# A graph layer and an expert layer on one Trainium2 core: the graph stage in six steps

## The chip, the cores and the metric

One core of a Trainium2 chip runs the whole program. The metric is device time of one execution in microseconds; lower is better. The kernel has an engine for matrix products (TensorE, PE), three for elementwise work (VectorE or DVE, ScalarE or ACT, GpSimd or POOL) and SyncE (SP), whose queue issues most of the DMAs.

## The reference

128 graphs of 128 nodes with 128 features, float32. A graph layer, then a mixture of 8 experts of which each node uses the best two; both add to x. `_layernorm` normalises over the features.

```python
degree = jnp.sum(adj_matrix, axis=-1)
d_inv_sqrt = jnp.power(degree, -0.5)
norm_adj = adj_matrix * d_inv_sqrt[:, :, None] * d_inv_sqrt[:, None, :]
transformed = jnp.einsum('bnf,of->bno', node_features, W) + b
output = jax.nn.relu(jnp.einsum('bnm,bmo->bno', norm_adj, transformed))
...
logits = xt @ Wr + br
probs = jax.nn.softmax(logits, axis=-1)
top_p, top_idx = jax.lax.top_k(probs, 2)
weights = top_p / top_p.sum(axis=-1, keepdims=True)
xn = (xt - mu) * jax.lax.rsqrt(var + LN_EPS)
xe = xn[None, :, :] * ln_g[:, None, :] + ln_b[:, None, :]
h = jax.nn.gelu(jnp.einsum('end,edh->enh', xe, W1) + b1[:, None, :], approximate=False)
y = jnp.einsum('enh,ehd->end', h, W2) + b2[:, None, :]
...
x = x + _L0_gnn_ref(_layernorm(x, axis=-1), adj, L0_gnn_W, L0_gnn_b)
x = x + _L0_ffn_ref(_layernorm(x, axis=-1), L0_ffn_Wr, ...)
```

## The kernel before

All order is written by hand: each engine has its own program, and semaphores (`x_ld`, `x1_ok` and so on) tie them. There are three stages.

**Graph stage.** Four graphs are a unit (`GPU`), 32 units in all. The helper `steps` runs a software pipeline: in step t an engine does stage s of unit t - s. Rings of six buffers (`RING_A`) hold x_in, adj_in and pair_rows. Step by step for one unit: SP loads x_in and adj_in (L340, L343); VectorE takes the statistics of x (L876), the degrees (L886) and z (L902, L903); GpSimd raises z to the power -0.5 (L465); TensorE transposes adj (L683), ScalarE copies it out (L575); VectorE makes the scales dinv, xs, nms (L913 to L931); ScalarE scales the rows into xd (L568, one activation a graph); TensorE multiplies (L701), ScalarE copies aggT (L588), TensorE multiplies by the weights (L692), ScalarE applies ReLU (L581). GpSimd adds x_in and relu into the second half of pair_rows (L455), which is the residual row; `x1_ok` tells it. Then the second normalisation: statistics of that row (L880, L892), z with the second epsilon (L898, L906), the same power instruction for both normalisations (16 columns), rt, nm2 and ratio (L922 to L935), and the normalised row into the first half of pair_rows, two graphs on VectorE (L939) and two on ScalarE (L594). TensorE transposes it (L718), ScalarE copies xnT (L602), TensorE makes the logits with a padded router weight (L709), VectorE scales them (L946). SP stores both halves of each row to token_rows (L348), after `xn_ok` and `xn_act_ok`, in the same step as the next loads: the queue takes x_in, adj_in and the store in order. A unit takes nine steps from load to logits.

GpSimd writes constant tables in `constants()` (L414 to L445), called once at its step 4, ahead of the sum of unit 0.

**Weights.** From step 34 on, TensorE and ScalarE fold the layer-norm scales into the expert weights and split them into two float16 parts: `products(e)` on TensorE (L734 to L741), `halves(k)` on ScalarE (L614 to L620), `low_of_w1(e)` on VectorE (L957). The 4 MB come in four loads (L360, L362) from step 30 on. `low_biases` on VectorE (L963, L965) and `small_biases` on ScalarE (L557 to L560) do the same for the biases.

**Router and lists.** VectorE finds the best two experts of all tokens (L987 to L1001) on tiles of 1024 elements, makes the number of the pair (28 pairs), a one-hot table (L1015), slots and finally the list of tokens by pair (up to L1109). A gather needs the list and the late store of the two weights of each token (`wab`, L370).

**Tile stage.** 155 tiles of 128 tokens that share a pair of experts: GpSimd gathers rows (L499), TensorE transposes the normalised half (`turn`, L825), ScalarE and VectorE split it in two float16 parts xh and xl (L652, L1118), TensorE makes both layers in split products (L818), ScalarE applies GELU twice (L660, L662), VectorE takes the low part (L1141) and combines (L1125, L1129), GpSimd scatters (L507).

## Time and profile before

| | us |
|---|---|
| median of 3 runs (lowest to highest) | 742.82 (742.48 to 745.39) |
| the profiled execution | 743.53 |
| its span, first to last instruction | 741.8 |

| engine | busy us | share |
|---|---|---|
| PE | 643.7 | 87% |
| DVE | 533.5 | 72% |
| ACT | 548.8 | 74% |
| POOL | 484.3 | 65% |

Shares are averages over stages: the tile stage, from 280 us on, has TensorE busy without a gap; ahead of it no engine is. A timeline row gives start, duration, the line and the operation, and how many instructions are merged; durations of neighbours overlap a little, so a pace is the difference of two starts. The chain of work that ended last is followed back from the last instruction to what released it.

### The profile page before, as it was taken

To read this page: it belongs to the slowest core of one execution; us is meant where nothing else is said; L and a number is where in the kernel's file an instruction comes from. 1 tells how busy PE (TensorE), PEld (TensorE's weight loads), DVE (VectorE), ACT (ScalarE), POOL (GpSimd) and SP (SyncE) were. 2 spreads that over 40 slices of the span, in tenths; PEclk is the share of its full clock that TensorE was granted. 3 is DMA by queue.
4 is the path that set the end of the run, shared out by engine and by line. 5 is a ranking of instruction groups with operands and counts; after the bars stand their busy time and mean duration, and the time that the engine had idled before them with its cause. 6 is when DMAs were issued, how large, how long until landed. Compare 5 with 4: busy or idle time off the path is not lost.

```text
span 741.8 us, 24854 instructions
## 1 busy us (share of the span) xinstructions
PE 643.7 (87%) x9162; PEld 603.2 (81%) x9162; DVE 533.5 (72%) x1721; ACT 548.8 (74%) x1011; POOL 484.3 (65%) x433
## 2 busy tenths in 40 slices
PE   3448677776977678999999999999999999999996
PEld 2448667775632447999999999999999999999996
DVE  6188879995668996766767767667677676676774
ACT  4589989996840776777777777777777777777773
POOL 8988778886502015767767677677676776776753
PEclk9769999998995658999999999999999999999999
DMA  6047667777800902222222222222222222223310
GB/s 177 0 124 211 189 184 214 215 227 229 254 28 2 7 8 78 70 65 73 69 70 70 66 71 70 63 69 70 70 69 64 73 69 67 70 70 68 62 32 1
DMA packets 82350, 68.37 MB, mean 92 GB/s; under 512 B 23824, under 2 KB 73126, under 8 KB 82246
## 3 DMA queue, kind: packets, MB, share of 16 engines
q1 hardware_dynamic: 69202, 37.89, 21.8%
q0 software_dynamic: 12400, 28.90, 14.3%
q8 instruction: 74, 1.21, 0.7%
q14 instruction: 30, 0.25, 0.1%
q10 hardware_dynamic: 644, 0.12, 0.1%
HBM read 41.57 MB, written 27.07 MB: 93 GB/s over the span
## 4 chain that ended last, share of the span: by engine, by line
PE 70%; ACT 8%; DMA 7%; DVE 5%; issue 4%; POOL 4%; SPq 1%; POOLq 0%; ACTq 0%; DVEq 0%
PE banks L818 58%; DMA adj_in<-in_adj 6%; PE banks L787 3%; ACT xd L568 3%; PE banks L825 2%; ACT pair_rows L594 2%; ACT relu L581 2%; PE banks L692 1%; PE banks L701 1%; PE banks L683 1%; PE banks L709 1%; PE banks L752 1%; PE banks L740 1%; ACT aggT L588 1%; PE banks L734 1%
## 5 line engine op out<-in xcount | busy, mean ns | idle before, releaser
L1141 DVE TENSOR_TENSOR hid_l<-banks,hid_h 128x1024 f16<-128x1024 f32 x155 | 189.8, 1225 | 132.6 <-ACT banks L662 132.6
L818 PE MATMUL banks<-xh,wts 128*128 128x128 f16 x2480 | 234.3, 220 | 1.9 <-DVE xl L1118 1.9
L660 ACT ACTIVATE hid_h<-banks 128x1024 f16<-128x1024 f32 x155 | 158.9, 1025 | 103.3 <-PE banks L818 103.3
L818 PE MATMUL banks<-wts,hid_h 128*128 x2480 | 233.0, 219 | 0.0
L818 PE MATMUL banks<-wts,hid_l 128*128 x1240 | 223.7, 219 | 0.0
L507 POOL DMA_INDIRECT out<-result,list_i x155 | 157.2, 1014 | 98.9 <-DVE result L1129 98.6
L818 PE MATMUL banks<-xl,wts 128*128 128x128 f16 x1240 | 216.8, 220 | 0.0
L499 POOL DMA_INDIRECT tile_row<-token_rows,list_i x155 | 159.5, 1029 | 83.7 <-issue 83.7
L818 PEld LDWEIGHTS banks<-xh,wts 128*128 x2480 | 197.8, 98 | 2.3 <-DVE xl L1118 2.3
L818 PEld LDWEIGHTS banks<-wts,hid_h 128*128 128x128 f16 x2480 | 190.6, 98 | 1.8
L662 ACT ACTIVATE banks<-banks 128x1024 f32<-128x1024 f32 x155 | 156.2, 1008 | 4.9
L818 PEld LDWEIGHTS banks<-xl,wts 128*128 x1240 | 121.7, 98 | 0.1
L818 PEld LDWEIGHTS banks<-wts,hid_l 128*128 128x128 f16 x1240 | 121.4, 98 | 0.0
L465 POOL TENSOR_TENSOR y<-z,neg_half 128x16 f32<-128x16 f32 (+1 forms) x37 | 95.3, 2575 | 36.1 <-DVE z L906 33.9
L818 PE MATMUL banks<-wts,ones 128*128 x310 | 67.9, 219 | 1.2 <-DVE result L1129 1.2
L683 PE MATMUL banks<-ident,adj_in 128*128 128x128 f32 x128 | 23.4, 315 | 41.8 <-DMA adj_in<-in_adj 41.8
L1129 DVE SCALAR_TENSOR_TENSOR result<-banks,tile_row,part 128x128 f32<-128x128 f32 x155 | 54.4, 351 | 5.4
L683 PEld LDWEIGHTS banks<-ident,adj_in 128*128 128x128 f32 x128 | 16.4, 159 | 47.2 <-DMA adj_in<-in_adj 26.2
L1125 DVE SCALAR_TENSOR_TENSOR part<-banks,tile_row 128x128 f32<-128x128 f32 x155 | 53.1, 343 | 1.2 <-PE banks L818 1.2
L568 ACT ACTIVATE xd<-x_in,nms,xs 128x128 f32<-128x128 f32 x128 | 53.2, 512 | 0.0
L701 PE MATMUL banks<-adjT,xd 128*128 128x128 f32 x256 | 40.0, 305 | 11.7 <-ACT xd L568 11.6
L825 PE MATMUL banks<-ident,tile_row 128*128 128x128 f32 x155 | 43.9, 283 | 5.8 <-DMA tile_row<-token_rows,list_i 5.8
(195 smaller groups left out, 955.3 us busy)
## 6 DMA issues: line engine op xcount, KB each, us to landing
token_rows<-pair_rows SPq DMA_DIRECT2D x32, 512.0 KB, 3.9
x_in<-in_x SPq DMA_DIRECT2D x32, 256.0 KB, 3.7
adj_in<-in_adj SPq DMA_DIRECT2D x32, 256.0 KB, 4.1
tile_row<-token_rows,list_i POOLq DMA_INDIRECT x155, 2.9
out<-result,list_i POOLq DMA_INDIRECT x155, 2.3
w_f<-in_w SPq DMA_DIRECT2D x2, 1024.0 KB, 7.1
token_rows<-wab SPq DMA_DIRECT2D x1, 128.0 KB, 22.3
gnn_w_in<-in_gnn_w ACTq DMA_DIRECT2D x1, 64.0 KB, 3.1
```

The source lines that it names most:

```text
L465: pool.tensor_tensor(y[:, r % 2, cols], z[:, r % 2, cols], neg_half[:, cols], ALU.pow).then_inc(y_ok, 1)
L499: pool.indirect_dma_start(tile_row[:, r, :], None, rows[:, :], bass.IndirectOffsetOnAxis(ap=list_i[:, u:u + 1].bitcast(U32), axis=0), boun ...
L507: pool.indirect_dma_start(out_rows, bass.IndirectOffsetOnAxis(ap=list_i[:, u:u + 1].bitcast(U32), axis=0), result[:, r, :], None, bounds_c ...
L568: last = act.activation(xd[:, r % 2, c], x_in[:, r, c], ACT.Identity, bias=nms[:, r % 2, c:c + 1], scale=xs[:, r % 2, c:c + 1])
L660: act.activation(hid_h[:, u % 3], z, ACT.Gelu, scale=1.0 / WSCALE).then_inc(hh_ok, 1)
L662: act.activation(z, z, ACT.Gelu, scale=1.0 / WSCALE).then_inc(hid_ok, 1)
L701: last = pe.matmul(bank[2][:, c * P:(c + 1) * P], xd[:, r % 2, c], adjT[:, r % 3, c * P:(c + 1) * P], start=True, stop=True)
L818: last = pe.matmul(out, stationary, moving, start=start, stop=stop)
L825: pe.transpose(bank[4 + u % 2][:, 0:P], tile_row[:, u % RING_B, 0:D], ident[:, :]).then_inc(xT_ps, 1)
L1125: dve.scalar_tensor_tensor(part[:, u % 2], y_n[0], tile_row[:, r, 2 * D:2 * D + 1], tile_row[:, r, D:2 * D], ALU.mult, ALU.add).then_inc(p ...
L1129: dve.scalar_tensor_tensor(result[:, r], y_n[1], tile_row[:, r, 2 * D + 1:2 * D + 2], part[:, u % 2], ALU.mult, ALU.add).then_inc(res_ok, 1)
L1141: dve.tensor_tensor(hid_l[:, u % 3], z_u, hid_h[:, u % 3], ALU.subtract).then_inc(hl_ok, 1)
```

## The change

The normalised row leaves the graph stage. pair_rows becomes `x1`, the residual row alone; it is stored raw (512 bytes), turned and multiplied raw. So that logits come out right, the router weights are centred by a product with `centre`, and the scale of a row is applied to its logits. Its mean and scale are kept in `scales`, go out with the late store (four numbers a token, columns D to ROW) and come back with the gather, behind which VectorE normalises the row (`normal_x`, into `xn`) ahead of the transpose.

The pipeline has six steps: STAT1, XD, GNN, STAT2, TURN, LOGITS. The residual sum moves from GpSimd to VectorE. One power of 16 columns becomes two of 8 (y1, y2). The constant tables of full width are made by ScalarE, after the loop, from short seeds that GpSimd writes in four portions (`tables`, steps 3 to 6). The scaled biases move from ScalarE to GpSimd (`high_biases`). The weight loads start at step 31 instead of 30. The top two of the first half of the tokens start in the last graph steps, and the eight `low_of_w1` are spread among the pieces (`top_two(half, part)`: the same operations as before on half the width). x and adj are laid out by unit, so that each partition reads 2048 bytes in one run. W1_BANK and W1_FREED give the first weight product four banks instead of three.

```diff
...
-ACT_XN = 2
+XN = 4
...
-    ROW = 2 * D + 2
+    ROW = D + 4
...
-        STAT2 = 5
-        STEPS_A = UNITS + STAT2
+        STAT1, XD, GNN, STAT2, TURN, LOGITS = 0, 1, 2, 3, 4, 5
...
-        W_LOAD, W_STEP = UNITS - 2, UNITS + 2
-        CONSTS = 15
+        W_LOAD, W_STEP = UNITS - 1, UNITS + 2
+        W1_BANK, W1_FREED = (0, 1, 2, 3, 0, 1, 2, 3), (0, 0, 0, 0, 1, 2, 3, 4)
+        CONSTS, SEEDS = 14, 3
...
-                    ge(sp, z_ok, u - RING_A + 1)
                     ge(sp, adjT_ps, u - RING_A + 1)
                     sp.dma_start(adj_in[:, r], pick(adj_u, u)).then_inc(adj_ld[r], 16)
-                if t.active[7]:
-                    u, m, r = t.unit(7)
-                    ge(sp, xn_ok, u + 1)
-                    ge(sp, xn_act_ok, u + 1)
-                    sp.dma_start(pick(rows_u, u)[:, :, 0:2 * D], pair_rows[:, r]).then_inc(rows_st[r], 16)
+                if t.active[TURN]:
+                    u, m, r = t.unit(TURN)
+                    ge(sp, x1_ok, u + 1)
+                    sp.dma_start(pick(rows_u, u)[:, :, 0:D], x1[:, r]).then_inc(rows_st[r], 16)
...
-            sp.dma_start(rows_c[:, :, 2 * D:2 * D + 2], wab[:, :, :]).then_inc(wab_st, 16)
+            sp.dma_start(rows_c[:, :, D:ROW], scales[:, :, 1:5]).then_inc(wab_st, 16)
...
+            pool.memset(centre[:, :], -1.0 / D).then_inc(wr_zero, 1)
...
+            def high_biases():
+                pool.wait_ge(small_ld, 16 * SMALL)
+                pool.wait_ge(lean_ok, LEAN)
+                pool.wait_ge(y1_ok, 3)
+                pool.tensor_scalar(b1_hl[0:E, :], b1_in[0:E, :], WSCALE, None, ALU.mult).then_inc(b1_ok, 1)
+                pool.wait_ge(b1_ok, 1)
+                pool.tensor_scalar(b1_hl[32:32 + E, :], b1_in[32:32 + E, :], WSCALE, None, ALU.mult).then_inc(b1_ok, 1)
+                pool.wait_ge(b1_ok, 2)
+                pool.tensor_scalar(b2_h[32:33], b2_in[32:33], WSCALE, None, ALU.mult).then_inc(b2_ok, 1)
+                pool.wait_ge(b2_ok, 1)
+                pool.tensor_scalar(wts[0:1, :, B2:WPE], b2_in[0:1], WSCALE, None, ALU.mult).then_inc(b2_ok, 1)
+                pool.wait_ge(b2_ok, 2)
...
-                if isinstance(t.i, int) and t.unit(0)[0] == 4:
-                    constants()
-                if t.active[4]:
-                    u, m, r = t.unit(4)
-                    ge(pool, relu_ok, u + 1)
-                    ge(pool, rows_st[r], 16 * m)
-                    pool.tensor_tensor(pair_rows[:, r, :, D:2 * D], x_in[:, r], relu[:, r % 2],
-                                       ALU.add).then_inc(x1_ok, 1)
-                if t.active[0] or t.active[STAT2]:
-                    u, m, r = t.unit(0)
-                    cols = slice(0 if t.active[0] else 2 * GPU, 4 * GPU if t.active[STAT2] else 2 * GPU)
-                    ge(pool, z_ok, u + 1)
-                    ge(pool, xs_ok, u - 1, UNITS)
-                    ge(pool, xn_ok, u - STAT2 - 1)
-                    ge(pool, xn_act_ok, u - STAT2 - 1)
-                    ge(pool, ratio_ok, u - STAT2 - 1)
-                    pool.tensor_tensor(y[:, r % 2, cols], z[:, r % 2, cols], neg_half[:, cols],
-                                       ALU.pow).then_inc(y_ok, 1)
+                if t.active[STAT1]:
+                    u, m, r = t.unit(STAT1)
+                    ge(pool, z1_ok, u + 1)
+                    ge(pool, xs_ok, u - 1)
+                    pool.tensor_tensor(y1[:, r % 2], z1[:, r % 2], neg_half[:, 0:2 * GPU], ALU.pow).then_inc(y1_ok, 1)
+                if t.active[STAT2]:
+                    u, m, r = t.unit(STAT2)
+                    ge(pool, z2_ok, u + 1)
+                    ge(pool, scale_ok, u - 1)
+                    pool.tensor_tensor(y2[:, r % 2], z2[:, r % 2], neg_half[:, 0:2 * GPU], ALU.pow).then_inc(y2_ok, 1)
+                if isinstance(t.i, int) and t.unit(0)[0] == 2:
+                    high_biases()
+                if isinstance(t.i, int) and SEEDS <= t.unit(0)[0] < SEEDS + 4:
+                    tables(t.unit(0)[0])
...
-                if t.active[STAT2 + 1]:
-                    u, m, r = t.unit(STAT2 + 1)
-                    par = (r + STAT2) % 2
-                    ge(act, nm2_ok, u + 1)
-                    for c in range(GPU - ACT_XN, GPU):
-                        last = act.activation(pair_rows[:, r, c, 0:D - 1], pair_rows[:, r, c, D:2 * D - 1], ACT.Identity,
-                                              bias=nm2[:, r % 2, c:c + 1],
-                                              scale=y[:, par, 3 * GPU + c:3 * GPU + c + 1])
-                    last.then_inc(xn_act_ok, 1)
...
+            for k in range(UNITS + TURN - W_STEP, E):
                 halves(k)
+            act.wait_ge(consts, CONSTS)
+            act.activation(iota_q[:, :, :], pair_no[:, :].unsqueeze(2).to_broadcast([P, PAIRS, B]),
+                           ACT.Copy).then_inc(wide_ok, 1)
+            act.activation(graph_before[:, :, :], later[:, :].unsqueeze(2).to_broadcast([P, B, PAIRS]),
+                           ACT.Copy).then_inc(wide_ok, 1)
+            halves(E)
             act.wait_ge(gap_ok, 1)
...
+            act.activation(iota_lo[:, :, :], low_no[:, :].unsqueeze(2).to_broadcast([P, P, WB]), ACT.Copy).then_inc(wide_ok, 1)
+            act.activation(iota_ge[:, :, :], iota_hi[:, :].unsqueeze(2).to_broadcast([P, LISTS + 1, DVE_HI]),
+                           ACT.Copy).then_inc(wide_ok, 1)
             act.wait_ge(slot_ok, 1)
...
+            pe.wait_ge(wr_zero, 3)
+            pe.matmul(bank[4][:, 2 * E:3 * E], centre[:, :], wr_in[:, :], start=True, stop=True).then_inc(prep_ps, 1)
...
-                pe.wait_ge(row_ld[u % RING_B], 16 * (u // RING_B + 1))
+                pe.wait_ge(xn_ok, u + 1)
                 ge(pe, xl_ok, u - 1)
-                pe.transpose(bank[4 + u % 2][:, 0:P], tile_row[:, u % RING_B, 0:D], ident[:, :]).then_inc(xT_ps, 1)
+                pe.transpose(bank[4 + u % 2][:, 0:P], xn[:, u % XN], ident[:, :]).then_inc(xT_ps, 1)
...
+                if isinstance(t.i, int) and t.unit(0)[0] >= UNITS + 1:
+                    first_half(t.unit(0)[0] - UNITS - 1)
+                if t.active[XD]:
+                    u, m, r = t.unit(XD)
+                    ge(dve, y1_ok, u + 1)
+                    ge(dve, relu_ok, u - RING_A + 1)
+                    dve.scalar_tensor_tensor(mr[:, r % 2], mv1[:, r % 2, :, 0], -1.0, y1[:, r % 2, 0:GPU],
+                                             ALU.mult, ALU.mult)
+                    dve.scalar_tensor_tensor(dinv[:, r], deg[:, r % 2], 0.0, y1[:, r % 2, GPU:2 * GPU],
+                                             ALU.is_gt, ALU.mult).then_inc(dinv_ok, 1)
+                    ge(dve, dinv_ok, u + 1)
+                    ge(dve, xd_ok, u - 1)
+                    dve.tensor_tensor(xs[:, r % 2], y1[:, r % 2, 0:GPU], dinv[:, r], ALU.mult)
+                    dve.scalar_tensor_tensor(nms[:, r % 2], mr[:, r % 2], 1.0, dinv[:, r], ALU.add,
+                                             ALU.mult).then_inc(xs_ok, 1)
+                if t.active[STAT1]:
+                    u, m, r = t.unit(STAT1)
                     ge(dve, x_ld[r], 16 * m + 16)
                     for c in range(GPU):
                         last = dve.bn_stats(stats1[:, r % 2, c], x_in[:, r, c])
+                    last.then_inc(stats1_ok, 1)
+                    ge(dve, y1_ok, u - 1)
+                    ge(dve, stats1_ok, u + 1)
                     ge(dve, adj_ld[r], 16 * m + 16)
                     dve.tensor_reduce(deg[:, r % 2], adj_in[:, r], AX.X, ALU.add)
                     for c in range(GPU):
                         last = dve.bn_aggr(mv1[:, r % 2, c], stats1[:, r % 2, c])
+                    last.then_inc(mv1_ok, 1)
+                    ge(dve, mv1_ok, u + 1)
+                    dve.tensor_scalar(z1[:, r % 2, GPU:2 * GPU], deg[:, r % 2], TINY, None, ALU.max)
+                    dve.tensor_scalar(z1[:, r % 2, 0:GPU], mv1[:, r % 2, :, 1], EPS, None, ALU.add).then_inc(z1_ok, 1)
+                if t.active[STAT2]:
+                    u, m, r = t.unit(STAT2)
+                    ge(dve, relu_ok, u + 1)
+                    ge(dve, rows_st[r], 16 * m)
+                    ge(dve, x1T_ps, u - RING_A + 1)
+                    dve.tensor_tensor(x1[:, r], x_in[:, r], relu[:, r % 2], ALU.add).then_inc(x1_ok, 1)
+                    ge(dve, x1_ok, u + 1)
                     for c in range(GPU):
+                        last = dve.bn_stats(stats2[:, r % 2, c], x1[:, r, c])
+                    last.then_inc(stats2_ok, 1)
+                    ge(dve, stats2_ok, u + 1)
+                    ge(dve, scale_ok, u - 1)
+                if t.active[TURN]:
+                    u, m, r = t.unit(TURN)
+                    ge(dve, y2_ok, u + 1)
+                    units = scales[:, bass.ds(GPU * u, GPU), :]
+                    dve.tensor_copy(units[:, :, 0:2].rearrange("p c n -> p n c"),
+                                    y2[:, r % 2].rearrange("p (n c) -> p n c", c=GPU))
+                    dve.tensor_copy(units[:, :, 2], mv2[:, r % 2, :, 0]).then_inc(scale_ok, 1)
+                if t.active[STAT2]:
+                    u, m, r = t.unit(STAT2)
+                    for c in range(GPU):
+                        last = dve.bn_aggr(mv2[:, r % 2, c], stats2[:, r % 2, c])
+                    last.then_inc(mv2_ok, 1)
+                    ge(dve, mv2_ok, u + 1)
+                    dve.tensor_scalar(z2[:, r % 2, 0:GPU], mv2[:, r % 2, :, 1], EPS, None, ALU.add).then_inc(ve_ok, 1)
+                    ge(dve, ve_ok, u + 1)
+                    dve.scalar_tensor_tensor(z2[:, r % 2, GPU:], z2[:, r % 2, 0:GPU], EPS, mv2[:, r % 2, :, 1],
+                                             ALU.mult, ALU.add).then_inc(z2_ok, 1)
+                if t.active[LOGITS]:
+                    u, m, r = t.unit(LOGITS)
+                    ge(dve, lg_ps, u + 1)
+                    ge(dve, scale_ok, u + 1)
...
-                    dve.tensor_tensor(rt[:, r5 % 2], z[:, par, 3 * GPU:], y[:, par, 3 * GPU:],
-                                      ALU.mult).then_inc(rt_ok, 1)
...
-                        last = dve.tensor_scalar(pair_rows[:, r5, c, 0:D - 1], pair_rows[:, r5, c, D:2 * D - 1],
-                                                 mv2[:, r5 % 2, c, 0:1], y[:, par, 3 * GPU + c:3 * GPU + c + 1],
-                                                 ALU.subtract, ALU.mult)
...
+            low_of_w1(0)
+            top_two(0, 3)
+            low_of_w1(1)
+            top_two(0, 4)
+            top_two(1, 0)
+            low_of_w1(2)
+            top_two(1, 1)
+            low_of_w1(3)
+            top_two(1, 2)
+            low_of_w1(4)
+            top_two(1, 3)
+            low_of_w1(5)
+            top_two(1, 4)
+            low_of_w1(6)
+            low_of_w1(7)
...
+            dve.wait_ge(wide_ok, 1)
             dve.tensor_tensor(onehot[:, :, :], iota_q[:, :, :],
                               q_h[:, :].unsqueeze(1).to_broadcast([P, PAIRS, B]), ALU.is_equal).then_inc(pairs_ok, 1)
             dve.wait_ge(exp_ok, 1)
...
+            def normal_x(u):
+                r = u % RING_B
+                dve.wait_ge(row_ld[r], 16 * (u // RING_B + 1))
+                ge(dve, xT_ps, u - XN + 1)
+                dve.tensor_scalar(xn[:, u % XN, 0:D - 1], tile_row[:, r, 0:D - 1], tile_row[:, r, D + 1:D + 2],
+                                  tile_row[:, r, D:D + 1], ALU.subtract, ALU.mult).then_inc(xn_ok, 1)
+
             numbers(slice(FIRST, LISTS))
+            normal_x(0)
+            normal_x(1)
             tokens(slice(FIRST, LISTS // 2))
             low_x(0)
             low_x(1)
             tokens(slice(LISTS // 2, LISTS))
+            normal_x(2)
+            normal_x(3)
...
+                if u + XN < LISTS:
+                    normal_x(u + XN)
...
+    by_unit = lambda a: np.asarray(a).reshape(len(a) // GPU, GPU, *a.shape[1:]).swapaxes(1, 2)
+    given = {"x": by_unit(x), "adj": by_unit(adj), "gnn_w": L0_gnn_W, "gnn_b": L0_gnn_b, "wr": L0_ffn_Wr, "br": L0_ffn_br,
...
```

## Rows read from the trace of the kernel before

**Rows 1.** Chain that ended last, start: start us, us, what

```profile
14.85 1.64 POOL y L465
...
38.45 1.24 POOL pair_rows L455
```

**Rows 2.** Timeline, VectorE: start us, us, engine line op out<-in xcount [idle before]

```profile
45.05 0.87 DVE L876 BATCH_NORM_STATS2 stats<-x_in 128x6 f32<-128x128 f32 x4
...
175.47 0.87 DVE L876 BATCH_NORM_STATS2 stats<-x_in 128x6 f32<-128x128 f32 x4 [3.49 <-DMA x_in<-in_x]
```

**Rows 3.** Timeline, ScalarE, one step of the graph loop

```profile
142.76 1.66 ACT L568 ACTIVATE xd<-x_in,nms,xs 128x128 f32<-128x128 f32 x4
...
146.25 0.93 ACT L594 ACTIVATE pair_rows<-pair_rows,nm,y 128x127 f32<-128x127 f32 x2
147.05 0.62 ACT L602 ACTIVATE xnT<-banks 128x512 f32<-128x512 f32 x1
147.54 1.64 ACT L568 ACTIVATE xd<-x_in,nms,xs 128x128 f32<-128x128 f32 x4
```

**Rows 4.** Timeline, VectorE, the same step

```profile
142.25 0.86 DVE L876 BATCH_NORM_STATS2 stats<-x_in 128x6 f32<-128x128 f32 x4
...
145.19 0.33 DVE L898 TENSOR_SCALAR z<-mv 128x4 f32<-128x4 f32 x1
...
146.20 0.59 DVE L939 TENSOR_SCALAR pair_rows<-pair_rows,mv,y 128x127 f32<-128x127 f32 x2
...
146.82 0.87 DVE L876 BATCH_NORM_STATS2 stats<-x_in 128x6 f32<-128x128 f32 x4
```

**Rows 5.** Timeline, VectorE: first steps, and a two-operand operation of 512 elements

```profile
7.68 0.86 DVE L876 BATCH_NORM_STATS2 stats<-x_in 128x6 f32<-128x128 f32 x4
...
9.81 0.16 DVE L915 SCALAR_TENSOR_TENSOR dinv<-deg,y 128x4 f32<-128x4 f32 x1
10.00 0.16 DVE L930 TENSOR_TENSOR xs<-y,dinv 128x4 f32<-128x4 f32 x1
...
222.73 0.69 DVE L957 TENSOR_TENSOR wts<-banks,wts 128x512 f16<-128x512 f32 x1
```

**Rows 6.** Timeline, GpSimd and VectorE: a power and an operation inside it

```profile
150.60 2.92 POOL L465 TENSOR_TENSOR y<-z,neg_half 128x16 f32<-128x16 f32 x1 [0.48 <-DVE z L906]
...
150.76 0.15 DVE L935 TENSOR_TENSOR ratio<-rt,y 128x4 f32<-128x4 f32 x1
```

**Rows 7.** Windows, TensorE: stretch, busy (instructions), granted clock, DMA share, GB/s

```profile
183.00:192.00 9.00, 6.35 (x55) 1.00 0.96 267
```

**Rows 8.** Timelines TensorE, VectorE; landing of w_f loads; page, hid_h activation

```profile
205.23 1.02 PE L734 MATMUL banks<-w_f,mix 128*128 128x512 f32 x2
...
207.68 1.03 PE L709 MATMUL banks<-wr_sb,xnT 128*128 128x104 f32 x8
...
213.22 1.21 DVE L987 TENSOR_TENSOR logits<-logits,br_all 128x1024 f32<-128x1024 f32 x1
...
230.70 2.02 DVE L1015 TENSOR_TENSOR onehot<-iota_q,q_h 128x3584 f16<-128x3584 f16 x1
...
DMA to landing us min/median/max: 6.5/7.1/8.0
...
L660 ACT ACTIVATE hid_h<-banks 128x1024 f16<-128x1024 f32 x155 | 158.9, 1025 | 103.3 <-PE banks L818 103.3
```

**Rows 9.** Timelines SyncE, VectorE; landing of DMAs that touch token_rows

```profile
238.88 0.40 SPq L370 DMA_DIRECT2D token_rows<-wab  x1
...
DMA to landing us min/median/max: 2.7/3.1/22.3
...
274.53 1.34 DVE L1096 TENSOR_TENSOR slots<-slots 128x1144 f32<-128x1144 f32 x1
```

**Rows 10.** Timelines: TensorE at the first tiles, VectorE in a later tile

```profile
280.20 0.47 PE L825 MATMUL banks<-ident,tile_row 128*128 128x128 f32 x1 [0.82 <-DMA tile_row<-token_rows,list_i]
...
499.96 1.23 DVE L1141 TENSOR_TENSOR hid_l<-banks,hid_h 128x1024 f16<-128x1024 f32 x1 [0.84 <-ACT banks L662]
```

372 lines of the change are left out of this document (158 added, 214 removed).

## The prediction

> **What bounds the kernel now.** I read the chain of work that ended last in order of time, then the timelines of the four engines over one step of the graph loop, then the drain of that loop, then the start of the tile loop. The profiled execution took 743.53 us for a span of 741.8; the median of the runs is 742.82, so I work in the span and take the median as span + 1.0.
>
> Four stretches matter. (a) The start: the chain lies on GpSimd from 14.85 to 39.7. After the fourth power operation it writes full-width tables, and the residual sum of unit 0 starts only at 38.45; no engine has anything to do meanwhile, since statistics, ReLU and loads wait for that sum [rows 1]. (b) The loop: from the statistics of unit 6 (45.05) to those of unit 31 (175.47) are 25 steps in 130.4 us, 5.22 each [rows 2]. An undisturbed step is shorter: ScalarE repeats after 4.78 us and is never idle in it [rows 3]; VectorE's own list takes 4.57 us from one first statistics to the next [rows 4]. The other 0.44 us a step are steps that waited for a load. The last one is plain: the statistics of unit 31 waited 3.49 us for x_in, queued behind a 1 MB weight load [rows 2]. (c) From 175.47 to the one-hot table of pairs at 230.70: eight more graph steps, eight weight products of 2.45 us each on TensorE (205.23 to 207.68), and the whole top-two chain, which starts after the last logits at 213.22 in pieces of 1.25 us for 1024 elements [rows 8]. (d) From 230.70 on: 43.8 us of lists until 274.53 [rows 8, 9], then 155 tiles at TensorE's pace, where VectorE is idle 0.84 us a tile [rows 10]. Only (a), (b), (c) and the first tile can change.
>
> **The loop.** ScalarE loses its two normalising activations, 147.05 - 146.25 = 0.80 us of 4.78, and needs 3.98 [rows 3]. TensorE keeps its work. GpSimd loses the 1.24 us sum and has two powers of 8 columns, 1.64 each, for one of 16 [rows 1, 6]. Loads: the store shrinks from 512 to 256 KB, the inputs come in runs of 2048 bytes a partition for four of 512, and SP's queue now lets x_in of unit u go right behind the store of unit u-5, whose sum is made in step u-2; statistics need it about 6 us later, where loads now have a step and too little. I take load waits to be gone: 0.44 us a step.
>
> So VectorE becomes the bound, and its list grows. Taken off its 4.57: the lock wait of 0.17 (the z operation at 145.19 takes 0.33 and not 0.16, as it ended with GpSimd's sum, which moves away); two tensor_scalar of the rows, 0.51 (146.20 until the logits, 146.82 less 0.11); rt, nm2 and ratio, 0.22 [rows 4]. Added: the residual sum, 512 elements from two operands: the row of 512 elements is 0.69 long and 0.61 in pace [rows 5]; it reads PSUM, while this reads SBUF twice, so its bounds are 0.55 and 1.24 (GpSimd's time for it, rows 1); I take 0.61, as the same engine and length are nearest. Two small copies, 0.15. Waits that were hidden by interleaving two chains: the pair 9.81 to 10.00 shows 0.19 for a 0.08 operation where the next depends on it [rows 5], so 0.11 for a wait; five more of them (first statistics, the sum, dinv, the variance, x1) are 0.55. Sum: 4.57 - 0.90 + 0.61 + 0.15 + 0.55 = 4.98, and since one of these five overlaps the wait at the sum, I take **4.92 us a step**, with 4.6 (waits free, 0.3 saved) and 5.2 as bounds. 25 steps: 123.0 for 130.4, **7.4 us less**. The sum that the change moves costs the bound engine more than the two removed operations gave back; what is won is the load waits.
>
> TensorE idles some 1.2 us a step in that loop. In 183 to 192 it was busy 6.35 of 9.00 us and kept the granted clock at 1.00, that is 2.4 GHz [rows 7], so I leave its clock alone.
>
> **The start.** The wide tables go to ScalarE, later, and the seeds cost GpSimd about 1.3 us a step in four steps. In the new order VectorE first scales unit u-1, then takes statistics of u. Until there is other work a step is scale 0.42, statistics and z 2.0 (7.68 to 9.81, less 0.1 [rows 5]), power 1.64 [rows 1], wake-ups 0.25: 4.3 us. Step 1 starts at 10.0, steps 2 and 3 at 14.3 and 18.6. Then GpSimd makes high_biases: 512, 512, 1024 and 1024 elements. No row shows GpSimd at them. At VectorE's 0.69 for 512 [rows 5] they are 4.1 us, at GpSimd's 1.24 for 512 of the sum [rows 1] 7.4; one operand is nearer to the first, so I take 4.5, which delays the scale of step 4 to 24.8. Steps 4 and 5 at 4.8, low_biases 1.8: statistics of unit 6 at **36.7** for 45.05, **8.3 us less** (bounds 5 to 11). Unit 31 is then at 36.7 + 123.0 = 159.7, 15.8 earlier.
>
> **The drain.** It has five steps after unit 31's load for eight. Step 32 starts at 164.2. VectorE's steps 32 and 33 take 2.75 and 3.05 (part 0 of the first half's top two lies in 33), TensorE's step 34 starts near 170. The weight loads start a step later in the program, at 158 to 169, and each 1 MB landed in 6.5 to 8.0 us [rows 8]; ScalarE needs the third in step 33 and waits some 2.4 us for it (bounds 0 and 5). With turns 0.44, logits 0.87 and products 0.0 to 2 the last logits are at about 179.5. Behind them VectorE has eight low parts at 0.6 and the rest of both halves at half of each 1.25: 15.1 us, ending near 194.6. TensorE has products 3 to 7, the sixth expert's ending near 191.7. ScalarE, however, puts the copies into iota_q and graph_before, 3584 elements each, between experts 6 and 7. From 512 and 1024 elements (0.62 and 1.025) an element costs 0.8 ns [rows 3, 8], so 3.1 us each (bounds 2.9 and 3.7), 6.2 together. So the high part of expert 7 comes at 191.7 + 0.6 + 6.2 + 0.5 = 199.0, and VectorE, which waits in low_of_w1(7), had been ready 4.4 us before. Queued behind that wait are the pair arithmetic (1.9 us) and the one-hot; the matmuls that count, and with them everything, wait for those. One-hot at 199.0 + 0.6 + 1.95 = **201.6** for 230.70: 29.1 us less in all, 13.3 of them here.
>
> **Behind it.** iota_lo and iota_ge on ScalarE (3 us by the same rate) lie beside VectorE's counts and slots, where ScalarE has nothing else, so they cost nothing; uncovered they would cost those 3 us. The late store has the same 16384 pieces of 16 bytes for 8: it landed after 22.3 us (238.88 to 261.2), and the first gather waits for the list until 274.53 [rows 9], 13 us of cover; its bounds are 22.3 and 44.6 us, and I take the first, since pieces and not bytes made 128 KB that slow. The Trainium skill ("DMA: Bandwidth & Descriptors", Specifications) says that transfers under 512 B are read-modify-write; both sizes are. By it nothing changes.
>
> The first tiles: normal_x(0) and normal_x(1) stand ahead of tokens and low_x(0). The second waits for the second gather, whose transpose is at 280.20 now [rows 10], so tokens (some 1.5 us) moves behind it and low_x(0) ends near 282.2, where the first product began 0.4 us behind that transpose: **+1.7 us** (bounds 0 and 3). Per tile normal_x adds 0.25 us under 0.84 of idle [rows 4, 10]: nothing while under it.
>
> **Sum.** 741.8 - 8.3 - 7.4 - 13.4 + 1.7 = 714.4 span, 716.1 profiled, **715.4** median.
>
> **Rivals.**
> 1. ScalarE's copies cost no stall, weights land in time and VectorE takes 4.65 a step: 5 + 2 + 7 less, 701. For it: every wait I added is 0.1 us that the next instruction may hide. Chance 0.12.
> 2. TensorE's clock falls in the loop, since its work thins. Its work is some 3.3 us a step (6.35 in 9.0, two steps [rows 7]); at half the clock 6.6, 1.7 over the pace, and with half the 25 steps so the time is 715 + 21 = 736. Against: the same row, with as much idle time at 1.00. Chance 0.10.
> 3. The late store takes 44.6 us: it would land 9 us after the list, 724. Chance 0.05.
> 4. The start does not open up (high_biases and seeds lock VectorE's small operations as the sum did at 145.19, [rows 4]), all its 8.3 lost: 724. This is the case that the change doesn't do what it says. Chance 0.07.
> 5. Slower: GpSimd's second power of a step (y2) runs from 5.1 to 6.75 after the step's start, so 1.83 us into the next, when VectorE scales with two SBUF operands. Were they exclusive, each step would grow by 1.83: 25 x 1.83 = 46, 761, and it decides above 1.1 us a step (27.4/25). The trace speaks against: ratio, two SBUF operands, took 0.15 us at 150.76 inside a power that ran from 150.60 to 153.52 [rows 6]. The Trainium skill ("SBUF — State Buffer", on the shared port pair) has such an exclusive lock between a VectorE operation with two SBUF inputs and a GpSimd operation that reads SBUF, the loser blocked for the whole instruction; by that rule this rival is what happens, by the row it isn't. Chance 0.03.
> 6. Slower: normal_x waits for GpSimd's gather or scatter issue (about 1.0 us each), 0.25 + 1.0 in place of 0.25 under the 0.84 idle. Above 0.84 + 0.18 a tile it eats the gain; at 1.25 it is 155 x 0.41 = 64, 779. Against: the same form ran in the old loop unhindered. Chance 0.04.
> The forecast has the other 0.59.
>
> **How the numbers follow.** The forecast's own bounds: loop 25 x 0.3 = 7 either way, start 3, drain 4, tile 1; they don't all fall together, so 705 to 725. With rivals 1 and most of 2: 701 to 733, which leaves out 5, 6 and the ends. A measurement of this kernel can tell about 0.5% (3.7 us) from none. Rivals 5 and 6 are slower, half a part of them near no change; all others are faster: 0.92, 0.02, 0.06.
>
> **What would show it.** First sum of unit 0 near 22 us; statistics 31 near 160; a pace of 4.9 with VectorE without idle time and ScalarE with 0.9 a step; one ScalarE group of two 3.1 us copies, and VectorE idle about 4 us ahead of the last low part, released by ScalarE; one-hot near 202; the first product 51.6 us behind the one-hot; 2.90 us a tile. Wrong if the pace is off 4.6 to 5.2, if that idle time is absent, or if a tile isn't 2.90.

## The result

The changed kernel takes 737.31 us in the median of 10 runs (736.74 to 738.86); the kernel before, on the same chip, 743.07 (740.02 to 748.17). The ratio is 0.9916 with a 95% interval of 0.9894 to 0.9939: 0.8% faster. The forecast was 715.4 us with a range of 701 to 733, so the time lies outside it, and only a fifth of the 27 us came. One execution of the run e5 below took 1099.6 us in a slow state of the chip, at a granted clock of 0.56; the median given for e5 has it in, and is 730.0 us without it.

Busy times and grouped rows of the profile after (busy us, mean ns | idle before it, releaser):

```profile
span 735.0 us, 25011 instructions
PE 644.2 (88%) x9162; PEld 603.3 (82%) x9162; DVE 584.1 (79%) x1823; ACT 531.0 (72%) x947; POOL 458.2 (62%) x433
L1180 DVE TENSOR_TENSOR hid_l<-banks,hid_h 128x1024 f16<-128x1024 f32 x155 | 189.8, 1225 | 93.9 <-ACT banks L677 93.9
L480 POOL TENSOR_TENSOR y<-z,neg_half 128x8 f32<-128x8 f32 x32 | 63.1, 1971 | 35.5 <-DVE z L915 35.3
L585 ACT ACTIVATE xd<-x_in,nms,xs 128x128 f32<-128x128 f32 x128 | 52.7, 482 | 39.9 <-DVE nms L898 39.9
```

VectorE has 50 us more work than before, ScalarE waits for it 39.9 us, and no engine is seen waiting for a load between unit 6 and unit 31 any more (from 42 to 178 us). The stretches against the forecast, in the span's time:

| | before | forecast | after |
|---|---|---|---|
| statistics of unit 6 | 45.05 | 36.7 | 42.13 |
| 25 steps, to the statistics of unit 31 | 130.4 (5.22 each) | 123.0 (4.92) | 135.6 (5.43) |
| unit 31 to the one-hot | 55.2 | 41.9 | 43.7 |
| one-hot to the first product | 49.9 | 51.6 | 52.6 |
| span | 741.8 | 714.4 | 735.0 |

The 20.6 us that are missing are 5.4 at the start, 12.6 in the loop, 1.8 in the drain and 1.0 ahead of the tiles, less 0.2 behind the first product. The start, on GpSimd (start us, us, operation [idle before]; this stands where [rows 1] had the wide tables):

```profile
17.16 1.64 POOL L480 TENSOR_TENSOR y<-z,neg_half 128x8 f32<-128x8 f32 x1 [2.74 <-DVE z L915]
19.00 1.51 POOL L466 TENSOR_SCALAR b_hl<-b_in 8x512 f16<-8x512 f32 x1 [0.21 <-POOL y L480]
20.59 1.48 POOL L468 TENSOR_SCALAR b_hl<-b_in 8x512 f16<-8x512 f32 x1
22.16 2.88 POOL L470 TENSOR_SCALAR b_h<-b_in 1x1024 f16<-1x1024 f32 x1
25.12 2.76 POOL L472 TENSOR_SCALAR wts<-b_in 1x1024 f16<-1x1024 f32 x1
27.97 1.65 POOL L480 TENSOR_TENSOR y<-z,neg_half 128x8 f32<-128x8 f32 x1
```

high_biases holds GpSimd for 9.0 us (19.00 to 27.97), and the power of unit 3 behind it; I had taken 4.5. VectorE waits for that power:

```profile
29.65 0.16 DVE L891 SCALAR_TENSOR_TENSOR mr<-mv,y 128x4 f32<-128x4 f32 x1 [5.52 <-POOL y L480]
```

The loop, VectorE's timeline over one step that is written out (answers to [rows 4]):

```profile
57.11 0.16 DVE L891 SCALAR_TENSOR_TENSOR mr<-mv,y 128x4 f32<-128x4 f32 x1
57.19 0.20 DVE L893 SCALAR_TENSOR_TENSOR dinv<-deg,y 128x4 f32<-128x4 f32 x1
57.42 0.16 DVE L897 TENSOR_TENSOR xs<-y,dinv 128x4 f32<-128x4 f32 x1
57.50 0.15 DVE L898 SCALAR_TENSOR_TENSOR nms<-mr,dinv 128x4 f32<-128x4 f32 x1
57.57 0.86 DVE L904 BATCH_NORM_STATS2 stats<-x_in 128x6 f32<-128x128 f32 x4
58.52 0.69 DVE L909 TENSOR_REDUCE deg<-adj_in 128x4 f32<-128x512 f32 x1
59.12 0.37 DVE L911 BATCH_NORM_AGGREGATE mv<-stats 128x2 f32<-128x6 f32 x4
59.53 0.17 DVE L914 TENSOR_SCALAR z<-deg 128x4 f32<-128x4 f32 x1
59.61 0.16 DVE L915 TENSOR_SCALAR z<-mv 128x4 f32<-128x4 f32 x1
59.68 0.68 DVE L921 TENSOR_TENSOR x<-x_in,relu 128x512 f32<-128x512 f32 x1
60.40 0.87 DVE L924 BATCH_NORM_STATS2 stats<-x 128x6 f32<-128x128 f32 x4
61.30 0.17 DVE L932 COPY scales<-y 128x8 f32<-128x8 f32 x1
61.38 0.17 DVE L934 COPY scales<-mv 128x4 f32<-128x4 f32 x1
61.45 0.37 DVE L938 BATCH_NORM_AGGREGATE mv<-stats 128x2 f32<-128x6 f32 x4
61.86 0.17 DVE L941 TENSOR_SCALAR z<-mv 128x4 f32<-128x4 f32 x1
62.06 0.16 DVE L943 SCALAR_TENSOR_TENSOR z<-z,mv 128x4 f32<-128x4 f32 x1
62.14 0.19 DVE L949 TENSOR_TENSOR logits<-banks,scales 128x32 f32<-128x32 f32 x1
62.25 0.16 DVE L891 SCALAR_TENSOR_TENSOR mr<-mv,y 128x4 f32<-128x4 f32 x1
```

No idle time is marked, VectorE sets the pace, and it is 62.25 - 57.11 = 5.14 us. The sum costs 0.72 (59.68 to 60.40), as forecast with its wait. But wherever an operation needs the one before it, the pace from start to start is 0.10 to 0.18 more than where the same form stands apart from the one that needs it (those paces are read from the other orders below): at xs, deg, z (59.53), stats (60.40), the copies, z (61.86) and z (62.06). Inside the Fori loop the steps are longer again:

```profile
88.44 0.18 DVE L932 COPY scales<-y 128x8 f32 x1 [0.16 <-DVE stats L924]
```

This copy goes to an address that is worked out from the loop's counter, and VectorE is idle for 0.16 us before it. Steps written out take 5.15 us, the middle ones of a loop pass 5.35, and those around a loop boundary 5.5 to 6.0.

The drain, on ScalarE and then VectorE:

```profile
211.97 3.18 ACT L634 ACTIVATE iota_q<-pair_no 128x3584 f16<-128x3584 f16 x1
215.05 3.18 ACT L636 ACTIVATE graph_before<-later 128x3584 f16<-128x3584 f16 x1
```

```profile
218.75 0.69 DVE L958 TENSOR_TENSOR wts<-banks,wts 128x512 f16<-128x512 f32 x1 [3.46 <-ACT wts L624]
221.46 2.03 DVE L1041 TENSOR_TENSOR onehot<-iota_q,q_h 128x3584 f16<-128x3584 f16 x1
```

That is what was forecast: two copies of 3.1 us each, and VectorE waiting behind them for the last W1H, 3.5 us (4.4 forecast). The late store landed after 21.6 us, under its cover. Ahead of the tiles something new stands: GpSimd's second gather keeps it for 2.17 us, and in e1 below, which takes high_biases off GpSimd, for 0.99. The second normal_x and the first product wait for it. The changed kernel, then e1:

```profile
268.19 2.17 POOL L522 DMA_INDIRECT tile_row<-token_rows,list_i  x1 [0.31 <-issue]
```

```profile
265.32 0.99 POOL L507 DMA_INDIRECT tile_row<-token_rows,list_i  x1 [0.30 <-issue]
```

### The profile page after: what moved, and what is told of

It reads as the page before. It is cut to its first block, busy times and chain, and to the rows that moved or that the text cites. A ratio compares the mean times of both kernels' runs of the same rounds, so it can differ in the third digit from the quotient of the medians.

```text
span 735.0 us, 25011 instructions
## 1 busy us (share of the span) xinstructions
PE 644.2 (88%) x9162; PEld 603.3 (82%) x9162; DVE 584.1 (79%) x1823; ACT 531.0 (72%) x947; POOL 458.2 (62%) x433
## 4 chain that ended last, share of the span: by engine, by line
PE 68%; DVE 3%; ACT 2%; issue 1%; DMA 1%; POOL 0%; POOLq 0%; DVEq 0%
PE banks L833 58%; PE banks L802 3%; PE banks L840 2%; PE banks L756 1%; PE banks L750 1%; PE banks L767 1%; DVE r_slot L1065 1%; DMA tile_row<-token_rows,list_i 1%; PE banks L712 0%; ACT graph_before L636 0%; ACT iota_q L634 0%; ACT hi_step L652 0%; PE banks L751 0%; ACT hid_h L675 0%; DVE onehot L1041 0%
## 5 line engine op out<-in xcount | busy, mean ns | idle before, releaser
L1180 DVE TENSOR_TENSOR hid_l<-banks,hid_h 128x1024 f16<-128x1024 f32 x155 | 189.8, 1225 | 93.9 <-ACT banks L677 93.9
L675 ACT ACTIVATE hid_h<-banks 128x1024 f16<-128x1024 f32 x155 | 158.7, 1024 | 104.4 <-PE banks L833 104.4
L480 POOL TENSOR_TENSOR y<-z,neg_half 128x8 f32<-128x8 f32 x32 | 63.1, 1971 | 35.5 <-DVE z L915 35.3
L585 ACT ACTIVATE xd<-x_in,nms,xs 128x128 f32<-128x128 f32 x128 | 52.7, 482 | 39.9 <-DVE nms L898 39.9
L485 POOL TENSOR_TENSOR y<-z,neg_half 128x8 f32<-128x8 f32 x32 | 53.7, 1679 | 21.8 <-DVE z L943 21.8
L731 PE MATMUL banks<-adjT,xd 128*128 128x128 f32 x256 | 38.5, 295 | 19.6 <-ACT xd L585 19.6
L1164 DVE TENSOR_SCALAR xn<-tile_row 128x127 f32<-128x127 f32 x155 | 52.5, 339 | 2.1 <-DMA tile_row<-token_rows,list_i 2.0
L731 PEld LDWEIGHTS banks<-adjT,xd 128*128 128x128 f32 x256 | 32.6, 199 | 25.5 <-ACT xd L585 25.5
## 6 DMA issues: line engine op xcount, KB each, us to landing
token_rows<-scales SPq DMA_DIRECT2D x1, 256.0 KB, 21.6
```

The costliest lines, as they stand in the source:

```text
L480: pool.tensor_tensor(y1[:, r % 2], z1[:, r % 2], neg_half[:, 0:2 * GPU], ALU.pow).then_inc(y1_ok, 1)
L485: pool.tensor_tensor(y2[:, r % 2], z2[:, r % 2], neg_half[:, 0:2 * GPU], ALU.pow).then_inc(y2_ok, 1)
L585: last = act.activation(xd[:, r % 2, c], x_in[:, r, c], ACT.Identity, bias=nms[:, r % 2, c:c + 1], scale=xs[:, r % 2, c:c + 1])
L675: act.activation(hid_h[:, u % 3], z, ACT.Gelu, scale=1.0 / WSCALE).then_inc(hh_ok, 1)
L731: last = pe.matmul(bank[2][:, c * P:(c + 1) * P], xd[:, r % 2, c], adjT[:, r % 3, c * P:(c + 1) * P], start=True, stop=True)
L1180: dve.tensor_tensor(hid_l[:, u % 3], z_u, hid_h[:, u % 3], ALU.subtract).then_inc(hl_ok, 1)
```

## The experiments

Theory: nothing is wrong with the changed kernel's plan; its gains were eaten by VectorE's list, which sets the pace with its waits and register work bared, and by the narrow multiplications on GpSimd. Rivals: the loads, ScalarE, GpSimd's powers or normal_x bound it, so that mending those would change nothing. Unit starts and steps are read from the rows of the first statistics (x_in) on VectorE; steps are start to start.

| kernel | median us | unit 6 | unit 31 | step, written out / in the loop |
|---|---|---|---|---|
| changed | 737.3 | 42.13 | 177.77 | 5.15 / 5.35 and more |
| e1 biases on ScalarE | 732.7 | 38.83 | 174.94 | 5.15 / 5.35 and more |
| e2 no loop | 730.5 | 42.03 | 171.02 | 5.15 |
| e3 tables last | 734.2 | 42.25 | 177.95 | 5.15 / 5.35 and more |
| e4 first order | 769.9 | 36.73 | 201.75 | 6.4 / 5.9 to 7.6 |
| e5 second order | 730.2 | 41.22 | 170.66 | 5.09 / 5.18 and more |
| e6 = e1+e2+e3 | 722.3 | 38.92 | 167.88 | 5.15 |
| e7 = e6 + second order | 723.0 | 39.90 | 168.01 | 5.10 |
| e8 sum on GpSimd | 732.3 | 43.91 | 170.93 | 4.82 / 4.97 and more |
| e9 = e6 + third order | 716.2 | 40.71 | 161.67 | 4.82 |
| e10 before + relayout | 738.5 | 45.79 | 170.18 | 4.98 mean |
| e11 normal_x twice | 737.5 | 41.97 | 177.64 | as changed |
| e12 = e6 + fourth order | 712.2 | 41.22 | 157.72 | 4.66 |

The kernel before moves by a per cent between runs (740 to 750), e10, which is made from it, by as much, and the others by 0.1 to 0.5%, so kernels made from the changed one are compared by their own medians. They ran on four chips; a difference of 2 us is trusted only with the trace's steps beside it.

**e1, the biases.** The four multiplications of high_biases as activations in ScalarE's step 3:

```diff
-                pool.tensor_scalar(b1_hl[0:E, :], b1_in[0:E, :], WSCALE, None, ALU.mult).then_inc(b1_ok, 1)
+                act.activation(b1_hl[0:E, :], b1_in[0:E, :], ACT.Copy, scale=WSCALE).then_inc(b1_ok, 1)
```

> The changed kernel with one edit: high_biases runs on ScalarE in its step 3, as before the change, and no longer on GpSimd. My theory: in the changed kernel the four narrow multiplications took GpSimd 9.0 us between its powers, and held the power of unit 3; without them unit 6's statistics start at about 37.5 instead of 42.13 us, and the time falls by 4 to 6 us, from 737.3 to about 732. Rival: the start is paced by VectorE or by the adjacency loads anyway, so another wait takes their place and the time stays within 1.5 us of 737.3.

Measured: 732.74 us (0.9853 [0.9827, 0.9879] of before). The theory holds: 4.6 us. Unit 6 comes 3.3 us earlier, not the 4.6 that I expected, and unit 31 2.8. In the profiled runs, which are 4.0 us apart, the other 1.1 lie between the one-hot and the first product, where the long second gather is gone. It took 2.17 us in each of the seven profiles with these multiplications on GpSimd and 0.99 to 1.00 in each of the seven without; why, no run shows. ScalarE takes 0.61 us for 512 elements and 1.04 for 1024, where GpSimd took 1.51 and 2.88.

**e2, the loop.**

```diff
-    for t in range(2 * ring):
-        peeled(t)
-    with eng.Fori(2, units // ring) as i:
-        for k in range(ring):
-            one(i, k, [True] * (last_stage + 1))
-    for t in range(units // ring * ring, units + last_stage):
+    for t in range(units + last_stage):
         peeled(t)
```

> The changed kernel with one edit: no Fori loop, every step of the graph stage is written out, so all addresses and wait values are constants; the work and its order are the same. My theory: in the changed kernel VectorE's steps take 5.15 us where they are written out, 5.35 inside the loop (18 steps), and some 1.2 us more at each of the loop's boundaries, since VectorE is now the engine that sets the pace and its register work is bared. So 18 x 0.2 + 3 x 0.5 to 1.2 = 5 to 7 us go: 737.3 to about 731, with steps of 5.15 us all along. Rival: the extra time comes of reading instructions or of the loads, and stays: steps near 5.35 or more, time within 1.5 us of 737.3 or above it.

Measured: 730.47 us (0.9818 [0.9793, 0.9842]), 6.8 less, with 5.14 to 5.15 us in all but one step from unit 12 on. The loop's cost is real: 135.64 - 128.99 = 6.65 us over 25 steps. Reading more instructions cost nothing that shows. The edit takes the loop from every engine, and from address work and loop boundary alike, so how the cost divides among them is not shown.

**e3, the tables.** The last halves(E) goes ahead of the copies into iota_q and graph_before.

> The changed kernel with one edit: in the drain ScalarE makes the last expert's halves before the wide copies iota_q and graph_before, not behind them. My theory: VectorE's 3.46 us of waiting for the last W1H goes, the one-hot starts 3.0 to 3.6 us earlier, and the time falls by as much: 737.3 to 734. Rival: something else is then late for the one-hot (iota_q itself, or the last product of the weights on TensorE), and under 1 us is gained.

Measured: 734.2 us (0.987 [0.9845, 0.9895]), 3.1 less. The theory holds, though the one-hot starts only 2.5 us earlier (218.93 for 221.46) and not 3.0 to 3.6, since the last W1H now waits 0.58 us for TensorE.

**e4, VectorE's list in another order.** The same instructions as: both statistics and the sum, then deg, first aggregation, mr and dinv, second aggregation, z1, z2, xs and nms, copies, logits.

> The changed kernel with one edit: VectorE's list of a step of the graph stage is put into another order, so that an instruction that waits for the result of another on VectorE no longer stands right behind it (the same instructions, loop and engines; the residual sum and both statistics come first, the reductions and small operations alternate between the two units). My theory: VectorE's own latencies (0.1 to 0.2 us at each of seven waits on itself) make some 0.7 to 0.9 us of its 5.15 to 5.35 us step; in the new order it keeps about 4.5 to 4.8 us a step, so 25 steps give back 12 to 20 us and the time is 718 to 726. Rival A: ScalarE (3.98 us busy, about 1.1 us idle a step) or GpSimd's two powers are then late, since the rings are short, and the step stays above 5.1 us: 735 or more. Rival B: the gaps are not waits but the fixed cost of each instruction, and nothing changes.

Measured: 769.87 us (1.0346 [1.0319, 1.0373]): slower than before, by something that neither the theory nor a rival had named. VectorE, ScalarE (two fences):

```profile
114.82 0.15 DVE L947 SCALAR_TENSOR_TENSOR nms<-mr,dinv 128x4 f32<-128x4 f32 x1
115.91 0.87 DVE L891 BATCH_NORM_STATS2 stats<-x_in 128x6 f32<-128x128 f32 x4 [0.37 <-issue]
118.38 0.69 DVE L898 TENSOR_TENSOR x<-x_in,relu 128x512 f32<-128x512 f32 x1 [1.59 <-ACT relu L598]
```

```profile
115.01 1.65 ACT L585 ACTIVATE xd<-x_in,nms,xs 128x128 f32<-128x128 f32 x4 [2.32 <-DVE nms L947]
117.04 1.12 ACT L598 ACTIVATE relu<-banks,dinv 128x128 f32<-128x128 f32 x4
```

The order made a ring: ScalarE cannot start until nms, at the list's end, and its ReLU ends at 118.16, 3.3 us after nms; the next sum waits for that, and nms in turn comes 3.1 us behind the sum (111.75 to 114.82). From sum to sum it is 118.38 - 111.75 = 6.63 us. What VectorE does between its waits had become shorter all the same (the rows from the sum to the logits run without a gap), so the theory was neither shown nor refuted by the time. The ring at the full granted clock is 6.4 us (four steps from 36.73 on, clock 1.00); in eleven of the 25 steps that clock was 0.66 to 0.85, the longest of them 7.60 us at 0.67, and how much of the time that adds was not separated. The next runs keep xs and nms first.

**e5 and e7, the second order**: mr, dinv, z2 of the unit before, xs, nms, first statistics, sum, deg, first aggregation, half of the second statistics, z1, the other half, logits, copies, second aggregation. GpSimd takes z2 ahead of z1. e6 is the three mends without it.

> The changed kernel with VectorE's list of a step put into a second order. The one before it (e4) kept xs and nms, for which ScalarE waits, at the end of the list, behind the residual sum that needs ScalarE's ReLU of the step before: a ring of sum to nms on VectorE (3.4 us) and scaling, adjacency copy and ReLU on ScalarE (3.3 us), 6.7 us a step. Here xs and nms stand first again, as in the changed kernel, and only what is behind them is spread: the sum behind the first statistics, z1 between the halves of the second ones, logits and copies before their aggregation, z2 at the start of the next step, where GpSimd takes it ahead of z1. My theory: e4 had VectorE's gaps closed (some 4.7 us of list without its wait), and was lost to that ring alone; now a step takes 4.6 to 4.9 us for 5.15 to 5.35 in the changed kernel, 25 steps give back 9 to 17 us: 737.3 to between 720 and 728. Rival A: ScalarE, GpSimd or the loads come due at this pace and the step stays above 5.1 us: 734 or more. Rival B: the closed gaps come back at other places, since each instruction has its own fixed cost: within 2 us of 737.3.

> The changed kernel with the three edits of the first runs together: no loop, high_biases on ScalarE, and the wide copies behind the last halves. If they touch three different stretches (start, loop, drain) their gains add: 4.6, 6.8 and 3.1 us from 737.3, so 722.8, within 1.5 us. Rival: the earlier start runs into the loads or the weights, and part of it is given back: 725 or more.

> The three mends and the second order of VectorE's list (as in e5) together, all written out. If the order is worth what I think, 0.3 to 0.5 us in each of the steps written out, this gives 722.8 less 8 to 12 us: 711 to 715, with steps of 4.6 to 4.8 us. Rival: at that pace the loads (two of 256 KB a step and one store) or ScalarE set the step, near 5.0: 719 or more.

Measured: e5 730.21 us (0.9795 [0.9753, 0.9836]), e6 722.3 (0.9692 [0.9655, 0.9729]), e7 723.01 (0.9693 [0.9656, 0.9729]). e6 shows that the three mends add to 0.5 us: they lie in three stretches. e5 missed its range of 720 to 728, with steps of 5.09 to 5.18 for 4.6 to 4.9, and e7 missed 711 to 715: written out, the order gives nothing. VectorE and GpSimd in e7:

```profile
110.30 0.37 DVE L959 BATCH_NORM_AGGREGATE mv<-stats 128x2 f32<-128x6 f32 x4
111.48 0.17 DVE L880 SCALAR_TENSOR_TENSOR mr<-mv,y 128x4 f32<-128x4 f32 x1 [0.81 <-POOL y L467]
114.66 0.17 DVE L931 TENSOR_SCALAR z<-mv 128x4 f32<-128x4 f32 x1
```

```profile
114.91 1.64 POOL L467 TENSOR_TENSOR y<-z,neg_half 128x8 f32<-128x8 f32 x1 [1.13 <-DVE z L931]
```

The list itself is down to 5.10 - 0.81 = 4.29 us: with nothing bared it is 0.86 shorter, which shows that the waits are what filled it. But z1 stands 3.2 us behind mr, the power takes 1.64, and mr waits for it: a ring of 5.10. In e5's loop the same idle time swallows most of the register work, which is why e5 gains there and e7 doesn't (25 steps: 129.4 us in e5 with the loop, 128.1 in e7 without).

**e8, the sum back on GpSimd**, at the head of its list, in the changed kernel.

> The changed kernel with the residual sum back on GpSimd, at the head of its list, as before the change. My theory: VectorE loses 0.72 us and a wait of 0.1 us a step and its list is about 4.4 us; GpSimd then has 1.25 for the sum and 3.3 for its two powers, 4.6 to 4.9 with its gaps, and becomes as long as VectorE. The step falls to 4.7 to 5.0 us and the time to 725 to 733: the move of the sum to VectorE was then a loss by itself. Rival: GpSimd's list stands between VectorE's steps in the order sum, power, power, so that the sum holds up the power for which VectorE waits at the start of its next step: 5.3 us or more a step, 737 or above, and the move of the sum was needed.

Measured: 732.32 us (0.9819 [0.9782, 0.9856]). The theory holds: 5.0 us faster, so moving the sum to VectorE was a loss by itself, as this kernel has VectorE's list. The steps are set by GpSimd (1.27 + 2 x 1.64 and its wake-ups). A VectorE operation that stands beside the sum is stretched (first VectorE, then GpSimd):

```profile
132.50 0.51 DVE L920 TENSOR_SCALAR z<-deg 128x4 f32<-128x4 f32 x1
```

```profile
131.71 1.27 POOL L481 TENSOR_TENSOR x<-x_in,relu 128x512 f32<-128x512 f32 x1
```

It takes 0.51 for 0.17 and ends with GpSimd's sum, as in [rows 4].

**e9 and e12, the third and fourth order**, on top of e6. e9: z1 ahead of the sum; first statistics, deg, aggregation, z1, sum, logits, second statistics, copies, aggregation. e12: from there the sum to the head of the step, ahead of mr, and the logits ahead of z1.

> The kernel of e7 (three mends, all written out) with VectorE's list in a third order. In e7 VectorE's list is down to 4.29 us a step, but it then waits 0.81 us at mr for GpSimd: z1 stands at 3.2 us of the step, and the power takes 1.64 us behind it, a ring of 5.10 us. Here z1 comes ahead of the residual sum: first statistics, degrees, their aggregation, z1, then the sum, logits, second statistics, copies, second aggregation; two waits on itself (0.1 us each) come back. My theory: the list is 4.4 to 4.6 us and the power (1.64 and 0.2 of waiting) lies within the 2.1 us behind z1, so a step takes 4.5 to 4.65: 25 steps give 11 to 15 us below e7 and e6 (723.0 and 722.3), so 707 to 712. Rival: ScalarE and TensorE (4.0 and 4.2 us busy a step, in turn waiting for each other) or the transfers hold the step at 4.9 or more: 717 or above.

> The kernel of e9 with two operations of VectorE's list moved: the residual sum stands at the head of the step, ahead of mr, and the logits between the aggregation and z1. In e9 a step is 4.82 us and a ring: from mr to z1's end 2.6 us on VectorE, and from there 2.2 us through GpSimd's power, which takes 2.01 us, for 1.64 where VectorE's sum does not start beside it. My theory: the power takes 2.01 only where the sum (two operands read from SBUF) starts beside it; here, with statistics and copies beside it, it takes 1.64, the ring is 4.4 to 4.5 and the list about as long: steps of 4.45 to 4.6, 716.2 less 5 to 9 us: 707 to 711. Rival A: the long power is bound to its place behind z1, whatever VectorE does beside it, and stays 1.9 to 2.0: step 4.8, time within 2 us of 716.2. Rival B: the sum, so early, waits for ScalarE's ReLU of the step before or overlaps the power's end and slows it: 4.7 us or more, time 713 or above.

Measured: e9 716.19 us (0.9629 [0.9595, 0.9662]), a step of 4.82; e12 712.16 (0.9541 [0.9509, 0.9572]), a step of 4.66. e9 gained 6 us, less than the 11 I wrote down; e12 gained 4 more, short of the 5 to 9 expected (712.2 for 707 to 711, a step of 4.66 for 4.45 to 4.6), and its profile tells why. GpSimd and VectorE in e9, then GpSimd in e12 (groups, busy us, mean ns):

```profile
115.76 2.01 POOL L467 TENSOR_TENSOR y<-z,neg_half 128x8 f32<-128x8 f32 x1 [0.48 <-DVE z L920]
```

```profile
115.59 0.69 DVE L926 TENSOR_TENSOR x<-x_in,relu 128x512 f32<-128x512 f32 x1
```

```profile
L467 POOL TENSOR_TENSOR y<-z,neg_half 128x8 f32<-128x8 f32 x32 | 52.4, 1639 | 25.9 <-DVE z L934 25.9
L462 POOL TENSOR_TENSOR y<-z,neg_half 128x8 f32<-128x8 f32 x32 | 52.4, 1638 | 34.0 <-DVE z L905 34.0
```

Where VectorE's sum has just started when the power is due, the power takes 2.01; in e12, where it is nowhere beside the power's start, all 64 powers take 1.64, and rival A falls. One step of e12, VectorE's two first statistics:

```profile
111.12 0.86 DVE L911 BATCH_NORM_STATS2 stats<-x_in 128x6 f32<-128x128 f32 x4
...
115.78 0.86 DVE L911 BATCH_NORM_STATS2 stats<-x_in 128x6 f32<-128x128 f32 x4
```

The step is 4.66 us with VectorE full again, now with three or four bare waits for seven. e12 beats both kernels: 4.6% below the one before, 25 us below the changed one.

**e10, one part alone**: the kernel before with x and adj sorted by unit.

> The kernel BEFORE the change with one part of it: x and adj are handed over sorted by unit, so that each load reads 2 KB in a row for a partition. Nothing else differs. My theory, from the prediction: the load waits of before (some 0.44 us a step, all told 11 us, up to 3.5 us at once) go and the statistics of unit 31 start 5 to 10 us earlier; the time falls from 743 to between 733 and 738. So most of what the change gained in all (5.8 us) is this part. Rival: the waits for loads stand in the shade of the ring through GpSimd's powers; then under 2 us are gained and the change's gain is from its drain.

Measured: 738.49 us, 0.9932 [0.9905, 0.9959]. It is just outside the 733 to 738 that I expected, but clear of no change. The statistics of unit 31 come 5.3 us earlier, and the 25 steps take 4.98 us on average for 5.22: of the 0.44 us a step that were load waits some 0.24 go with the layout alone. The rest does not: from unit 6 to unit 31 TensorE still waits 28 us for adjacency loads (34 before) and VectorE 7.9 for x_in (8.0). A load lands hardly sooner (median 3.6 us for 3.7, and 3.8 for 4.1), so how the layout shortens the step is not shown. So with 0.7% this one part is worth nearly as much as the change in all (0.8%).

**e11, normal_x twice.**

```diff
+                dve.tensor_scalar(xn_more[:, u % XN, 0:D - 1], tile_row[:, r, 0:D - 1], tile_row[:, r, D + 1:D + 2],
+                                  tile_row[:, r, D:D + 1], ALU.subtract, ALU.mult)
```

> The changed kernel with normal_x doubled: each tile's normalising of the gathered rows is done twice, the first time into a spare buffer. The computation is the same. My theory, from the prediction: VectorE is idle 0.6 us of each 2.90 us tile, so 0.34 us more are hidden, and only the first tiles (two of them ahead of the first product) pay: 737.3 plus 0 to 2 us. Rival: VectorE's place between the products is on the path (its result is what the transposes wait for), and each of 156 tiles pays 0.1 to 0.34 us: 753 to 790.

Measured: 737.51 us (0.9914 [0.9881, 0.9946]), no difference. Who waits in the tiles (us, times):

```profile
L1183 DVE TENSOR_TENSOR hid_l<-banks,hid_h x155: 1223/1225/1226, 279.2 to 726.0; 128x1024 f16<-128x1024 f32 x155
its engine sat idle before it (us, times) until:
  ACT banks L678: 54.8, 155
```

The idle time falls from 93.9 to 54.8 us, 39.1/155 = 0.25 us a tile, and all of it is taken from the cover. In the tiles, putting the normalising behind the gather was free: a tile takes 2.90 us in the kernel before, in the changed one and here.

## Why the prediction was wrong

**Right.** The direction. That load waits in the loop go: no step of the changed kernel waits for a load (the 0.44 us; by e10's pace the layout alone gives about half of it). That VectorE becomes the bound; ScalarE waits for it 1.3 us a step (0.9 forecast). The first sum of unit 0: 21.73 us, "near 22", for 38.45. The cost of the sum (0.61 and a wait). TensorE's clock: 1.00 granted from 42 to 178 us, so rival 2 fell; in the kernel before it was 0.96 from 45 to 175, which I had not looked at, and what that cost there is not shown. The drain: ScalarE's copies (3.1 us each) and the wait behind them, shown by e3; 43.7 us for 41.9, the difference arising ahead of the last logits. The late store (21.6 us; rival 3 fell). The tiles: 0.25 us a tile under cover (rival 6 fell, e11); the 1.0 us ahead of them is the long second gather. Rival 1 (a step of 4.65, no stall) fell with the step and the stall. Rival 4 fell too: the start opened, and VectorE's small operations beside high_biases were held up by at most 0.4 us (0.52 for 0.17 at 21.58); what cost the time is the power behind high_biases, for which VectorE sat idle 5.5 us.

**Wrong, first: "one operand is nearer to the first, so I take 4.5".** high_biases took 9.0 us, above even my upper bound of 7.4. VectorE's 0.69 us for 512 elements is no guide to GpSimd: it took 1.5 for 512 elements on 8 partitions and 2.8 to 2.9 for 1024 on one, 2.7 to 2.9 ns an element with one operand, against 2.4 with two ([rows 1], 1.24 for 512). The row of the same engine was the nearer one. Of the 5.4 us at the start e1 gives 3.3 back, and with the gather's 1.1 the time falls by 4.6. The Trainium skill ("Trainium Architecture — The Big Picture", The five engines, in one table) puts GpSimd at half of VectorE's speed for streaming elementwise work; as an estimate from that page twice my 4.1 would be 8.2, and the four rows above add up to 8.63, so the trace is near that estimate.

**Wrong, second: "five more of them are 0.55".** The list does hold 4.24 us of work (the paces of the step shown above, with each dependent one counted at what its form takes where it need not wait). I had 0.49 for new waits, beside 0.19 that my sum held from the old list (4.57 - 0.90 + 0.61 + 0.15 - 4.24). The step has seven, 0.10 to 0.18 each, 0.91 in sum, and none overlaps another as I had assumed: 5.15 and not 4.92, which over 25 steps is 5.8 us. e7 shows the size from the other side: with every wait covered by other work the list is 4.29.

**Wrong, third: a step that was left out.** I read one undisturbed step and multiplied it by 25. Eighteen of them run in a Fori loop, where addresses and wait values come out of registers, and the sum has no term for that; e2 shows that the loop costs 6.65 us here, and e5 beside e7 speaks for most of it going where VectorE has idle time in each step. With it the mean step was 5.43, outside the 4.6 to 5.2 that the prediction gave as its sign. In the kernel before the same kind of loop runs; that its engines had slack for it there is argued and wasn't tried.

5.8 and 6.65 make the 12.6 us of the loop within 0.2. With the first and the third error mended the changed kernel would stand at 737.3 - 4.6 - 6.8 = 725.9, 10.5 above the forecast; 5.8 of them are the second, 2.1 stay at the start (unit 6 at 38.83 in e1 for 36.7) and 1.8 in the drain, and 0.8 are not traced.

**What the plan was worth.** The change won its load waits and its start, and spent them on the engine that it made the bound: e8 shows that with the sum left on GpSimd it would have been 5 us faster. That holds for this order of the list: in e12, with the sum on VectorE, a step takes 4.66, less than e8's 4.82 where written out, and the sum on GpSimd together with the other mends wasn't tried. The normal rows behind the gather, at no cost in the tiles and some 1.5 us ahead of them (one-hot to first product 51.4 in e1 for 49.9 before), and the tables out of GpSimd's way were right; how much the tables gave in the kernel before by themselves wasn't tried.

## To carry to other kernels

When work moves to the engine that sets the pace, price its list with the waits on itself and, inside a loop, with its register work; then reorder, for the same instructions took 5.15 or 4.66 us a step. Before reordering, draw each ring through the other engines: what an engine hands over must stand early, and what it needs back late (e4 lost 33 us to this, e7 its whole gain). And take a price from a row of the same engine, even of another operation, before one of another engine.

## What the hardware did that I had not expected

A GpSimd operation was no cheaper an element for a narrow operand: 2.88 us for 1024 elements on one partition, 1.24 for 512 on 128 partitions ([rows 1]). ScalarE took 1.04 for the 1024.

VectorE and GpSimd hold each other up, but only in part. A power that comes due 0.1 to 0.2 us after VectorE's sum of two SBUF operands has begun takes 2.01 us and not 1.64: 0.37 of the 0.52 us that were left of the sum (e9, 115.76 to 116.28). A small VectorE operation beside GpSimd's sum lasts until that ends (0.51 for 0.17, e8). The Trainium skill ("SBUF — State Buffer", Who interferes with whom) has this as a lock which the first to start keeps for its whole instruction. On the first row the trace agrees: the power gets going about when the sum ends. It agrees on the second as well, if that operation, with one SBUF operand, ran in one of the two-port modes in which the page lets such an operation contend; the trace doesn't show the mode. On the third row it doesn't agree: xs, two SBUF operands, took 0.16 us at 57.42, inside a power that ran from 57.16 to 58.80:

```profile
57.16 1.64 POOL L485 TENSOR_TENSOR y<-z,neg_half 128x8 f32<-128x8 f32 x1 [0.45 <-DVE z L943]
59.85 2.01 POOL L480 TENSOR_TENSOR y<-z,neg_half 128x8 f32<-128x8 f32 x1 [1.05 <-DVE z L915]
```

So a power does not block for its length, and rival 5 fell as [rows 6] had said; why it doesn't, no run here shows. Nor did high_biases: xs, at 19.10 beside a multiplication that ran from 19.00 to 20.51, was done after 0.53 us.
